# One core, a gated attention and mixture-of-experts block: indirect row transfers issued one per slot, pair turns moved by two

## What was changed

Four things. The 32 scatters of a group, which were issued four in every third slot (two in each slot in step 9), are issued about one in each slot. The four gathers of a chunk of 128 tokens, which were issued together in one slot, are issued in four successive slots, and for the first group two in each of two. In an odd step the new group's units begin at turn 14 and no longer at turn 12, and turns 12 and 13 go to the group before. With that, two units of the first group move out of step 3, and the last step has 20 turns; six more slots follow it.

```diff
-FINAL = 12
+FINAL = 18
...
-        for u in range(18 if s > STEPS else 16):
+        for u in range(18 + 2 * (s == LAST) if s > STEPS else 16):
             if 6 <= u < 10 and s < LAST:
                 continue
             behind, now = (s - 5) // 2, (s - 3) // 2
-            g = now if s % 2 == 0 or u >= 12 else behind
+            g = now if s % 2 == 0 or u >= 14 else behind
...
 def scatter_slot(n, s):
-    return SCATTER + (n // 4 * 3 if s < STEPS else n // 2)
+    return SCATTER + (n * 15 // 16 if s < STEPS else n)
...
-            def gather(n):
+            def gather(n, ks):
                 g, c = n // CHUNKS, n % CHUNKS
-                if n >= CHUNKS + ROWS_RING:
+                if n >= CHUNKS + ROWS_RING and ks[0] == 0:
                     pool.wait_ge(added, n - ROWS_RING + 1)
                 dst = rows_ring[buffer(n)] if g else xscan
-                for k in range(TOPK):
+                for k in ks:
                     pool.indirect_dma_start(...)
...
-                due = chunk_due(i, s, lambda g: 0)
-                if due:
+                for lag in range(TOPK):
+                    due = chunk_due(i, s, lambda g: lag)
+                    if not due or due[0] == 0 and lag > 1:
+                        continue
                     g, c, n = due
-                    if c == 0:
+                    if c == 0 and lag == 0:
                         ...
-                    if g == 0 and n:
+                    if g == 0 and n and lag == 0:
                         pool.wait_ge(added, n)
                     keep_pace(i, s)
-                    gather(n)
+                    gather(n, [lag] if g else [2 * lag, 2 * lag + 1])
...
             for c in range(CHUNKS):
-                gather((GROUPS - 1) * CHUNKS + c)
+                gather((GROUPS - 1) * CHUNKS + c, range(TOPK))
```

## The computation

```python
x = x + tanh(g_xattn[0]) * L0_xattn(layernorm(x), ...)   # tanh of 77 text rows x 256 against every token
x = x + tanh(g_ffn[0]) * L0_ffn(layernorm(x), ...)
x = x + tanh(g_xattn[1]) * L1_xattn(layernorm(x), ...)   # 16 heads, 77 keys
x = x + tanh(g_ffn[1]) * L1_ffn(layernorm(x), ...)

def L1_ffn(x):
    topk_idx, tw = route(x)                              # 4 of 16 experts, weights
    combine = (one_hot(topk_idx, E) * tw[..., None]).sum(1)
    h = einsum('td,edf->etf', x, gate_w)
    u = einsum('td,edf->etf', x, up_w)
    y = einsum('etf,efd->etd', silu(h) * u, down_w)
    routed = einsum('etd,te->td', y, combine)
    sh = silu(x @ sh_gate_w) * (x @ sh_up_w) @ sh_down_w
    return routed + sh
```

## Baseline

| | |
|---|---|
| median of 3 runs | 1565.16 us (1564.55 to 1565.59) |
| profiled execution, its own time | 1565.66 us |
| its span | 1563.8 us |
| PE busy | 1285.8 us (82%) |
| ACT busy | 1081.9 us (69%) |
| DVE busy | 973.7 us (62%) |
| POOL busy | 530.8 us (34%) |
| mean granted TensorE clock | 0.924 |

### One profiled run, no edit

The page is one execution under the profiler, slowest core; times in us unless marked ns, Lnnn a source line. Parts: engine busy times, 40 slices in busy tenths (PEclk is TensorE's granted clock), DMA queues, the critical chain, the costliest instruction groups (busy, mean ns, idle before and its releaser), DMA issues.

```text
span 1563.8 us, 34625 instructions
## 1 busy us (share of the span) xinstructions
PE 1285.8 (82%) x11876; PEld 757.0 (48%) x11876; DVE 973.7 (62%) x2365; ACT 1081.9 (69%) x1781; POOL 530.8 (34%) x505
## 2 busy tenths in 40 slices
PE   5776776877688899997998899989997897979860
PEld 2211331343235564654565545645565676667750
DVE  7985457537853775379646885797448867323423
ACT  5999786977597799877988897877993352323220
POOL 1100121031463121424642545237435343704316
PEclk9977896998799999999999999999999997989995
DMA  7654403311023343344534564444447545679964
GB/s 226 219 194 118 91 1 81 95 48 34 27 102 80 90 111 101 83 121 117 168 92 106 157 172 115 126 109 143 109 116 200 169 116 139 207 186 246 262 182 121
DMA packets 228148, 202.55 MB, mean 130 GB/s; under 512 B 117099, under 2 KB 185875, under 8 KB 227987
## 3 DMA queue, kind: packets, MB, share of 16 engines
q1 hardware_dynamic: 203731, 155.24, 37.9%
q0 software_dynamic: 12288, 33.57, 6.9%
q10 hardware_dynamic: 11968, 11.54, 2.3%
HBM read 107.49 MB, written 67.63 MB: 112 GB/s over the span
## 4 chain that ended last, share of the span: by engine, by line
PE 43%; DVE 26%; ACT 18%; issue 6%; POOL 4%; DMA 3%; SPq 1%; POOLq 0%; DVEq 0%; ACTq 0%
ACT tanh_tiles L1217 15%; PE psF L989 7%; PE psE L835 5%; PE psE L837 4%; PE psE L836 4%; PE psY L835 3%; PE psY L837 2%; PE psY L836 2%; DVE stats L1394 2%; PE psF L835 2%; PE psF L841 2%; DVE xn L1420 2%; POOL work L821 2%; PE psF L836 1%; PE psF L837 1%
## 5 line engine op out<-in xcount | busy, mean ns | idle before, releaser
L1217 ACT ACTIVATE tanh_tiles<-feat,text_bias 128x512 f32<-128x512 f32 x1232 | 774.9, 714 | 66.4 <-DVE feat L1590 58.1
L989 PE MATMUL psF<-tanh_tiles,wslide 128*32 128x512 f32 x2464 | 371.9, 662 | 61.0 <-ACT tanh_tiles L1217 60.7
L1236 ACT CAST hid<-tile 128x512 f16<-128x512 f32 x128 | 78.6, 614 | 147.2 <-DVE tile L1619 139.6
L768 POOL TENSOR_TENSOR hid<-tile,hid 128x512 f16<-128x512 f32 x76 | 88.4, 1164 | 250.6 <-ACT hid L1236 250.0
L821 POOL TENSOR_TENSOR work<-work 128x512 f16<-128x512 f32 (+1 forms) x80 | 95.5, 1197 | 223.1 <-DVE work L1756 223.1
L835 PE MATMUL psY<-down,hid 128*128 128x256 f16 x512 | 143.9, 281 | 30.3 <-DMA down<-down_split 13.9
L1619 DVE TENSOR_TENSOR tile<-tile,psE 128x512 f32<-128x512 f32 x128 | 87.4, 683 | 120.3 <-PE psE L837 68.0
L792 POOL DMA_INDIRECT xs_rows<-xs,slot_i x128 | 126.4, 987 | 99.7 <-issue 35.0
L989 PEld LDWEIGHTS psF<-tanh_tiles,wslide 128*32 128x32 f32 x2464 | 54.4, 113 | 199.8 <-ACT tanh_tiles L1217 152.0
L835 PE MATMUL psE<-xg,gate_hi 128*128 128x128 f16 x768 | 142.6, 221 | 6.9 <-issue 4.9
L835 PE MATMUL psE<-xg,up_hi 128*128 128x128 f16 x768 | 144.9, 219 | 1.5 <-ACT tile L1244 1.3
(11 more groups left out here) (302 smaller groups left out, 2899.5 us busy)
## 6 DMA issues: line engine op xcount, KB each, us to landing
down<-down_split SPq DMA_DIRECT2D x208, 256.0 KB
y_rows<-hid SPq DMA_DIRECT2D x52, 256.0 KB, 2.7
xs_rows<-peakT SPq DMA_DIRECT2D x24, 512.0 KB, 6.8
y_rows<-tanh_tiles ACTq DMA_DIRECT2D x44, 256.0 KB, 3.6
down_split<-hid SPq DMA_DIRECT2D x18, 256.0 KB, 3.3
xscan<-in_x SPq DMA_DIRECT2D x8, 512.0 KB, 5.2
x<-in_x SPq DMA_DIRECT2D x8, 512.0 KB, 5.6
w_lin<-w_split SPq DMA_DIRECT2D x15, 256.0 KB, 3.1
```

Source lines behind the costliest of these rows:

```text
L768: pool.tensor_tensor(hid_lo[:, n], tile[:, v.n % 2], hid_hi[:, n], ALU.subtract).then_inc(glo_done, 1)
L989: last = pe.matmul(psF[32 * j:32 * j + 32, RHO, :], wslide[:, c, 31 - g:63 - g], tanh_tiles[:, st.at(SETS, 2 * g + c) % HRING, j], start=g ...
L1217: act.activation(tanh_tiles[:, n % HRING, j], feat[:, c], ACT.Tanh, bias=text_bias[:, c, col:col + 1]).then_inc(h_ready, 1)
L1236: act.copy(hid_hi[:, n], tile[:, v.n % 2]).then_inc(ghi_done, 1)
```

## On the chip

The edit hardly moved the run time (+0.43%).

| | before | after |
|---|---|---|
| median | 1564.21 us (10 runs, 1560.97 to 1565.59) | 1570.39 us (10 runs, 1567.82 to 1573.21) |
| profiled execution, its own time | 1565.66 us | 1575.81 us |
| its span | 1563.8 us | 1574.1 us |
| PE / DVE / ACT / POOL busy, us | 1285.8 / 973.7 / 1081.9 / 530.8 | 1292.0 / 975.5 / 1080.4 / 528.3 |
| mean granted clock | 0.924 | 0.926 |

The ratio is 1.0043, 95% interval [1.0032, 1.0053]: the kernel is slower by about 6.7 us by that ratio. The profiled execution of the changed kernel is 5 us above its median, so its trace shows more than the typical loss.

The account below looks back on a forecast made before the run. The prediction took TensorE to set the pace in the last stretch, and PE to be busy in step 3. Tail +2, step 3 -5 and GpSimd -2 summed to -5 us: 1560 us, between 1549 and 1570 in 8 of 10 cases.

Parts of the forecast that it names:

- The removed hole in step 9: Steps 9 and 10: two more units cost 10.7 us, 8 to 9 us of TensorE's 9.3 us hole go; about +2 us.
- Two units fewer in step 3: Step 3: 120 matmuls leave, worth 10.7 us at most where PE is busy, limited by ScalarE's tanh; -5 us.
- Freed from bursts, GpSimd: GpSimd: single transfers stop holding up low halves of hidden rows and scores, scatters reach score slots; 2 us gained on balance.
- The rival: Late scatters leave the hole behind turn 13, step 3 gives nothing; about 1574 us; slower by over 0.2% had chance 0.18.

## Looking back

### Why the time rose by 0.43% where a fall was forecast

The main cause is that GpSimd's single DMA issues, the split gathers above all, stand among GpSimd's short chain instructions, where the bursts had not been. With the gathers put back into one slot and the scatters ended before the scores (four in every three slots), the new plan of turns in place, the kernel took 1563.43 us against 1562.17 us before, ratio 1.0001 [0.9988, 1.0013], where the change has 1.0043. With the new plan alone, gathers and scatters as before, the ratio was 1.0014 [1.0003, 1.0025], so that the finer issues of the change cost 4.5 us with an uncertainty of 2.4 (of the 95% intervals, as below). From the kernel before to the changed one in three steps:

- The new plan of turns: 2.2 us (0.5 to 3.9). Between traces in which no down weights land late, the stretch from the `grank` reduction of step 9 to the end is 247.7 us without the new plan (one trace) and 248.7 to 250.3 us with it (six).
- The scatters in single issues: 1.1 us with an uncertainty of 2.7, from 1.0014 to 1.0021, which is within the noise. In steps 5 and 7 of the traces the single scatters in slots 31 to 35 cost 1.6 us among the scores' low halves (the parts of the scores that GpSimd computes), and the steps grew by 1.1 us over the bursts. Ending the scatters in slot 29 instead took the ratio from 1.0043 to 1.0027, and with whole gathers from 1.0021 to 1.0001: 2.5 and 3.1 us, each near the size of its uncertainty (3.3 and 2.9 us), while steps 5 and 7 fell by 1.5 and 1.6 us. Two scatters a slot there cost 15.3 us more than one.
- The split gathers: 3.4 us, for putting them back alone took the ratio from 1.0043 to 1.0021. Three more pairs of runs have the same sign: 4.1 us with early scatters (1.0027 to 1.0001), and 6.6 us with burst scatters, both with the new plan (1.0056 to 1.0014) and with the old (1.0042 to 1). The traces give: step 6 is 161.4 us in the mean of five traces with them split and 158.9 in six with them whole, step 8 122.2 and 121.3 us, 3.4 us in all.

The forecast step by step:

- *The removed hole in step 9 pays for most of two units of 5.3 us, +2 us.* Right. TensorE had stood still from about 1365 to 1374 us, because the loads of the down weights stood behind SyncE's wait for the last scatter; now there are 104 matmuls in the 8 us from 1371 on. From the same reduction in step 9 to the last group's first SiLU the time went from 66.4 to 65.9 us with two units more in it, although the last scatter went out at 1371.8 us and not at about 1366 as forecast. Behind the last SiLU it rose from 57.3 to 58.2 us. The traces without late landings, above, put the tail's cost at 1 to 2.6 us.
- *Two units fewer in step 3 give 5 us, because PE was busy for 39.6 of 40 us there.* This step failed: they gave nothing. Step 3 had 160.7 us before, 161.0 with the whole change, 159.5 and 162.4 in two traces with burst scatters and the two units gone, 160.6 and 161.2 with early scatters. Where it was shorter by 1.2 us, step 4 was longer by 1.1; steps 3 and 4 together took 313.2 us before and 313.2 us or more in each trace with the new plan. PE's busy time did fall by 5.2 us in those windows, but as idle time. A share of PE near 100% (its ends are modelled) did not say that PE was what the step waited for. That the step goes at the pace of the chain through scores, low halves, value products and norms on four engines is argued; what supports it is that two scatters a slot among the low halves lengthened step 3 by 3.4 us.
- *Freed from bursts, GpSimd gives 2 us on balance.* This is the other step that failed, and it has the wrong sign: with the plan held, the finer issues cost 4.5 us, 6.5 us off. The forecast counted what a burst of 5 us holds up, and did name that scatters reach into the slots of the scores, but took it for small; it had no term for the split gathers beside the chain. Spread out, the issues met the low halves of the scores, which have 0.36 us between them: five of them took 7.72 us from first to last and not 6.09. And they moved GpSimd's other instructions under VectorE's: a split pair of gathers let one 1.16 us instruction of GpSimd begin early, and VectorE's work on the step's chain took 2.93 us and not 1.38.
- *The rival: the hole stays and step 3 gives nothing, 1574 us.* Its second half came true, its first not.

What stays open: with the scatters in bursts again and the gathers split, six runs gave 1.0056 [1.0035, 1.0077], no less than the change, though its steps 3, 5 and 7 were shorter by 1.1 to 1.5 us each; step 4 gave 1.2 us of it back, the rest was not found. Each single issue also waits for its slot's work on another engine before it goes out; the rows among the low halves show no such wait (0.15 to 0.16 us of idle time before each scatter), but no run took it out. Nor did any run separate what the split costs in step 10. Putting back the gathers of the first group alone gave 1.0033 [1.0018, 1.0048], those of the others alone 1.0031 [1.0019, 1.0044]: neither is told apart from the change.

### What to carry to other kernels

An engine that is busy for a third of the time can still be on the critical path in certain slots: ask not how long a burst is but which instruction stands behind each single issue, and whether it has slack. Put side work into the slots where the engine's own chain work is absent, in bursts if need be; here splitting four gathers of a burst over slots cost 3.4 to 6.6 us in four pairs of runs, and two scatters a slot among the scores 15.3 us more than one. Ask also which instruction of another engine will run beside the one that moves. Taking work from a stage shortens it only if the chain that ends it ran through that work; look at what released the engine, not at its busy share.

### What the runs showed of the hardware that was not expected

- Four TENSOR_SCALAR instructions of VectorE (128x256 f32) took 2.93 us and not 1.38 when a 1.16 us TENSOR_TENSOR of GpSimd began among them, in all five traces with the first group's gathers split (2.93 to 3.02 us). The first of them took it all: 1.87 us and not 0.41, until 0.16 us after GpSimd's had ended. The indirect DMA issues are not what held it: before, the four ran beside three of them and took 1.38 us.
- A cast of VectorE (128x512, f32 to f16) took 0.42 to 0.46 us in the changed kernel with GpSimd not computing, and 1.87 to 1.91 us where a single scatter or gather had moved a low half of GpSimd under it.
- A short idle stretch of TensorE (2.44 us where it had been 1.84) was followed by 3.4 us at mostly the lower clock level, in most executions and not in all; step 6 was about 3 us longer in the traces that have it (161.0 to 162.6 us against 157.7 to 159.5).
- Late landings of down weights in step 10 (8.7 to 11.8 us of the chain each), with a DMA share of 1.15 in the changed kernel's window from 1445 to 1465 us, appeared in some of the executions, of kernels with and without the change's parts; the last group's units took 123.9 us without them and up to 133.2 us with them. What brings them about stayed open. One trace of a kernel did not do to place a loss of 6 us; eleven did.
